# Threshold search: the count for a second candidate as a Sign with accumulator on ScalarE

**Trace summary.** One profiled execution on the slowest core, in us unless ns is written; L12 is line 12 of the kernel. 1 busy time (PEld: TensorE's weight loads), 2 busy tenths in 40 slices (PEclk: granted clock), 3 DMA queues, 4 the chain that ended last, 5 costly groups with the idle time before them and its releaser, 6 DMA issues.

```text
span 676.9 us, 12787 instructions
## 1 busy us (share of the span) xinstructions
PE 573.7 (85%) x5078; PEld 498.0 (74%) x5078; DVE 459.4 (68%) x1188; ACT 267.5 (40%) x560; POOL 154.2 (23%) x154
## 2 busy tenths in 40 slices
PE   5589999759959975779988999998796876899997
PEld 5369888648847554667877798887686756699997
DVE  3866787765867465655893678686654684997873
ACT  2325565414223457355150444453123222544441
POOL 0223322100002210000000558764050002253420
PEclk9779999678959875868999999998997987799999
DMA  8910000000010000300001700000000001122100
GB/s 301 411 64 2 2 1 2 2 1 1 1 62 2 1 1 1 80 1 1 1 1 47 326 1 1 2 1 2 1 2 1 2 1 63 62 76 112 63 1 32
DMA packets 8396, 29.43 MB, mean 43 GB/s; under 512 B 1809, under 2 KB 3473, under 8 KB 6033
## 3 DMA queue, kind: packets, MB, share of 16 engines
q1 hardware_dynamic: 8336, 28.61, 11.6%
HBM read 28.08 MB, written 0.52 MB: 42 GB/s over the span
## 4 chain that ended last, share of the span: by engine, by line
PE 61%; DVE 28%; ACT 5%; issue 4%; POOL 1%; DMA 0%; SPq 0%; DVEq 0%; ACTq 0%
PE psum L499 19%; PE psum L480 11%; PE psum L490 6%; PE psum L573 5%; PE psum L556 5%; DVE RC L1237 5%; PE psum L511 3%; PE psum L526 3%; PE psum L543 3%; PE psum L662 2%; DVE PR L1549 2%; DVE st L1128 2%; DVE Y L1143 1%; ACT RC L909 1%; DVE PR L1330 1%
## 5 line engine op out<-in xcount | busy, mean ns | idle before, releaser
L909 ACT ACTIVATE RC<-BIG,nbias 128x2048 bf16<-128x2048 uint16 x31 | 62.0, 1999 | 45.7 <-DVE nbias L1234 45.7
L1237 DVE TENSOR_SCALAR RC<-BIG,cand 128x2048 bf16<-128x2048 uint16 x93 | 66.3, 770 | 1.1
L511 PEld LDWEIGHTS psum<-onesb,RC 128*128 128x128 bf16 x1488 | 43.4, 98 | 31.3 <-issue 25.9
L511 PE MATMUL psum<-onesb,RC 128*128 128x1 bf16 x1488 | 46.7, 164 | 21.5 <-DVE RC L1237 19.6
L1670 POOL TENSOR_TENSOR QD<-FV,hmask 128x256 f32<-128x256 f32 (+1 forms) x32 | 26.7, 858 | 150.8 <-DVE FV L1524 135.2
L573 PE MATMUL psum<-KT,QD 128*128 128x256 f32 x192 | 52.8, 401 | 1.7 <-issue 1.2
L1643 DVE TENSOR_TENSOR BIG_r<-RC,BIG_r 128x512 fp32r<-128x512 f32 x32 | 44.7, 1449 | 6.5 <-ACT BIG_r L1107 6.5
L945 ACT ACTIVATE PR<-PR,nmx 128x256 f32<-128x256 f32 x64 | 32.0, 500 | 38.5 <-DVE nmx L1335 38.4
L891 ACT ACTIVATE lnv<-mv,eps 128x2 f32<-128x2 f32 x20 | 5.9, 294 | 102.4 <-DVE mv L1131 99.1
L1681 POOL TENSOR_SCALAR BIG<-ident,rinv 128x128 f32<-128x128 f32 x64 | 37.7, 602 | 29.1 <-DVE rinv L1312 28.1
L471 PE MATMUL psum<-ident,Z 128*128 128x128 f32 x64 | 12.3, 329 | 33.1 <-DVE Z L1140 22.5
(11 more groups left out here) (252 smaller groups left out, 1399.9 us busy)
## 6 DMA issues: line engine op xcount, KB each, us to landing
RA<-in_fw SPq DMA_DIRECT2D x8, 1024.0 KB, 4.8
RC<-in_ffn_w SPq DMA_DIRECT2D x2, 1024.0 KB, 11.7
RA<-in_lin_w SPq DMA_DIRECT2D x2, 1024.0 KB, 18.2
CTX<-in_ctx SPq DMA_DIRECT2D x1, 1792.0 KB, 16.3
rows<-in_rows SPq DMA_DIRECT2D x1, 1738.0 KB, 7.3
RB<-in_mask SPq DMA_DIRECT2D x2, 512.0 KB, 5.4
RC<-in_eq_w SPq DMA_DIRECT2D x1, 1024.0 KB, 4.9
RC<-in_ek_w SPq DMA_DIRECT2D x1, 1024.0 KB, 7.0
```

Source lines behind the costliest of these rows:

```text
L511: ins = pe.matmul(ps[:, q:q + 1], smask[:, q, i * P:(i + 1) * P], onesb[:], start=(i == 0), stop=(i == 15))
L909: act.activation(smask[:, 0, :], KEY[:, 0, :], ACT.Sign, bias=nbias[:], accum_out=signs[:])\
L1237: dve.tensor_scalar(smask[:, q, :], key(q, phase), cand[:, q:q + 1], None, ALU.is_lt)\
```

**Old kernel.**

| | before |
|---|---|
| median of 3 executions | 680.18 us (679.75 to 681.62) |
| profiled execution, span | 676.9 us, granted PE clock 0.897 |
| busy PE / PEld / DVE / ACT / POOL | 85% / 74% / 68% / 40% / 23% |
| the chain that ended last | PE 61%, DVE 28%, ACT 5%, issue 4%, POOL 1% |
| of it the search's lines | DVE L1237 5%, PE L511 3%, ACT L909 1% |

**Task.**

```python
def _perturb_attractive(w, scale=SCALE, sparsity=SPARSITY):
    a = jnp.abs(w)
    flat = a.ravel()
    n = flat.shape[0]
    k = max(1, int(n * sparsity / 2))
    s = jnp.sort(flat)
    thr_bot = s[k - 1]
    thr_top = s[n - k]
    tier = jnp.where(a >= thr_top, -1.0, jnp.where(a <= thr_bot, 1.0, 0.0))
    return w + scale * w * tier
...
pre = jnp.einsum('bsh,ehf->besf', x, W1s) + b1s[None, :, None, :]
act = jax.nn.gelu(pre)
y = jnp.einsum('besf,efh->besh', act, W2s) + b2s[None, :, None, :]
```

**Change tried.** The count for q = 1 moves from DVE's compare and 16 matmuls on PE to a second Sign on ACT. The tiles nbias and signs get a second column, the compares and the matmuls run for q = 2 and 3 only, and DVE waits for both Signs of a step, then converts both sums in one instruction.

```diff
-    nbias = sb("nbias", [P, 1])
-    signs = sb("signs", [P, 1])
+    nbias = sb("nbias", [P, 2])
+    signs = sb("signs", [P, 2])
...
-                for q in range(1, 4):
-                    pe.wait_ge(S("smask_ready"), 3 * s + q)
+                for q in range(2, 4):
+                    pe.wait_ge(S("smask_ready"), 2 * s + q - 1)
...
-            act.activation(smask[:, 0, :], KEY[:, 0, :], ACT.Sign, bias=nbias[:], accum_out=signs[:])\
-               .then_inc(S("signs_ready"), 1)
+            for q in range(2):
+                act.activation(smask[:, q, :], KEY[:, q, :],
+                               ACT.Sign, bias=nbias[:, q:q + 1], accum_out=signs[:, q:q + 1])\
+                   .then_inc(S("signs_ready"), 1)
...
-            dve.tensor_scalar(nbias[:], cur[:, 0:1], -1.0, 0.5 - bit(s), ALU.mult, ALU.add).then_inc(S("cand_ready"), 1)
+            dve.tensor_scalar(nbias[:], cur[:, 0:2], -1.0, 0.5 - bit(s), ALU.mult, ALU.add).then_inc(S("cand_ready"), 1)
...
-            for q in range(1, 4):
+            for q in range(2, 4):
...
-                dve.wait_ge(S("signs_ready"), s + 1)
-
-                dve.tensor_scalar(cnt[:, 0:1], signs[:], -0.5, LIN * D / P / 2, ALU.mult, ALU.add)
+                dve.wait_ge(S("signs_ready"), 2 * s + 2)
+
+                dve.tensor_scalar(cnt[:, 0:2], signs[:], -0.5, LIN * D / P / 2, ALU.mult, ALU.add)
                 ps = finished(dve, ("cnt", s))
-                dve.tensor_copy(cnt[:, 1:4], ps[:, 1:4]).then_inc(taken(("cnt", s)), 1)
+                dve.tensor_copy(cnt[:, 2:4], ps[:, 2:4]).then_inc(taken(("cnt", s)), 1)
```

**Forecast.** It took search steps to become bound by ACT's two Signs, with PE leading the chain at 61%. Stage losses 1 + 6 + 4 + 7 = 18 us, less about 1 us for saved matmuls, gave 697 us, range 689 to 704.

**After the run.** The kernel now needs 1.2% more time.

The changed kernel took 687.54 us in the median of five executions (685.37 to 696.67), the kernel before beside it 680.18 us. The ratio is 1.0121 with a 95% interval of 1.0065 to 1.0177: slower by 7.4 us. The longest execution, 696.67 us, counts as a slow one and is left out of the ratio. Timed again later it took 690.73 us (687.28 to 694.60) against 680.45 us, ratio 1.0173 (1.0117 to 1.0229). The executions of this kernel lie further apart than those of the kernel before, and the profiled one, 694.76 us with a span of 693.0 us, is among the long ones; the last part comes back to that.

What follows compares the result with a forecast made beforehand.

Steps and rivals of the forecast that it cites:

- the early steps: Early attention 1 us, late attention 6 us for four batches, rotary projections 0 because other matmuls cover the second Sign.
- the relief: DVE and PE save 0.77 us and 16 matmuls (0.4 us) a step; about 1 us counted, only where on the path.
- The step becomes ACT's: In each search step, level branches become two Signs of 4.2 us against 1.6 us on DVE; ACT ends 2 us later.
- The late steps: Retention stage: two steps fully exposed, 4 us; clean expert: three to four of five steps exposed by 2.1 us, 7 us.
- the Sign's price: Second Sign's exposed time over all stages, before subtracting saved matmuls: 1 + 6 + 4 + 7 = 18 us.
- The way to the other side: Other work covers the second Sign nearly everywhere; saved matmuls, perhaps 4 us on the path, give 676 us; chance of faster 0.03.

**Why the prediction had the direction right and the size wrong.**

The cause of the outcome: the second Sign adds 2.0 us to ACT's branch of every step, and in the retention stage and the clean expert, where DVE already waited for the first Sign, nothing covers it in most steps; in the early steps what it costs and what the relief of DVE and PE gives back cancel. With two Signs in the 10 late steps alone, and the old split in the other 21, the kernel took 689.8 us against 680.3; with two Signs in the 21 early steps alone it took 680.6. With the second Sign cut to 64 of its 2048 columns the changed kernel took 666.9 us. DVE's wait for the sums grew from 13.5 to 71.8 us.

*The step becomes ACT's.* Forecast: two Signs in a row take 4.2 us, the other branch (compares and their counting matmuls) falls to 1.6. Shown: right for ACT. A Sign takes 1994 ns in the mean, the second starts 1.99 us after the first (in one step of the clean expert at 312.90 and 310.91), with the readout of the first under it, and the sum is taken 4.1 us after the start of the first. The other branch of that step took 2.1 us, from the first compare to the last count. The Trainium skill, page "ScalarE: Activation LUTs", section "What ACT_TABLE_LOAD costs", gives about 1990 ns for an activation of 2048 columns with a bias operand; by that the trace agrees.

*The late steps.* Forecast: 4 us in retention and 7 us in the clean expert, 11 in all. Shown: right. With the late steps alone the time was 9.5 us more, and its trace lost 3.8 us in retention (from step 20 to step 25) and 6.8 us in the clean expert. Both traces of the full change lost 7.1 us in the clean expert, but only 1.5 us in retention. That smaller loss goes with the clock: in the first two steps of retention the trace of before had a granted clock of 0.90, both traces of the change 1.00. The kernel with two Signs in the early steps alone has the old split in this stage and also ran at 1.00; against it the change lost 4.1 us from step 20 to step 25 (52.34 against 48.26 us), the forecast's 4. The view by windows of these two first steps, with stretch, busy times of PE, PEld, DVE, ACT and POOL, granted PE clock, DMA share and GB/s, for before, early steps alone, and the change:

```profile
220.78:237.98 17.20, 16.67 (x130) 8.88 (x129) 7.96 (x27) 8.94 (x11) 4.37 (x4) 0.90 0.00 1
```

```profile
227.25:242.11 14.86, 14.82 (x116) 8.30 (x115) 7.43 (x26) 10.81 (x13) 4.29 (x4) 1.00 0.00 1
```

```profile
224.37:240.84 16.47, 15.75 (x103) 8.22 (x102) 7.86 (x25) 12.57 (x15) 5.54 (x4) 1.00 0.00 1
```

*The early steps.* Forecast: 1 us in early attention, 6 in late attention, 0 in the rotary projections, so 7 us up to step 20. Shown: 1 us in early attention; in late attention 3.2 and 1.9 us in the two traces of the change, and 5.8 us in the trace with the early steps alone, whose code is the same up to there; over the steps 16 to 20 of the rotary projections 1.6 us gained back; and over executions no loss that can be told from noise, 680.6 against 680.3 us with an interval of 2 us to either side. That the relief is what cancels the Sign's price there is read from the paces and from the runs of the whole kernel; no run separates the two in the early steps alone. The regular pace of late attention rose by 1.27 us per batch where 1.6 to 2 were forecast. For the rotary projections the forecast held the second Sign to be covered, which is right (with the Sign added and nothing relieved a step took 5.98 us, before 5.96), and went on that nothing would change, which is wrong: a step went from 5.96 to 5.66 us.

*The step that failed: the relief, "less about 1 us where the matmuls saved were on the path".* The forecast took the two branches of the old step for level and let DVE's and PE's relief count only where they set the pace, so it priced the shorter compares at nothing and the saved matmuls at 1 us. But the masks' branch has a second customer: PE takes its jobs in order, and its next projection or attention matmul stands behind the count of the last mask. In each step of the rotary projections the projection behind it begins 1.9 us after the compares instead of 2.55, 0.66 us earlier; 0.45 of that stay when the 16 matmuls are put back, and are the compare's. With the second Sign made short (64 of its columns) the gain came to 13.4 us over the whole kernel, 8.8 us of it with the 16 matmuls put back, hence from DVE's compare. With the second Sign added to the kernel before and nothing relieved, the time rose by 15.3 us, near the forecast's 18 for the Sign; the full change rose by 7.4 us, and by 10.3 us when timed again. So 5 to 8 us of the relief survive in the change, where 1 was forecast; this accounts for 4 to 7 of the 6 to 9.5 us by which 697 was too high. The remaining 3 us are the Sign's price, 18 against 15.3 us; they are within the noise of that run (its interval is 3.6 us to either side), and its trace was 19 us behind when the weights were perturbed. In late attention none of the relief survives in the pace (13.98 us for two steps with it, 13.97 without). In the rotary projections 0.3 us a step does. Retention and the clean expert cost 1.5 and 7.1 us with the relief, in the traces against before, and 3.0 and 8.3 us without it.

*The way to the other side.* Forecast: 676 us, if other work covered the second Sign nearly everywhere, with 4 us of matmuls on the path. Shown: it is not covered in the late steps; had it been, the gain would have been near the 13 us of the kernel with the short Sign, and not 4, since the forecast left out the compare there too.

*The clock.* It was not in the sum. Fewer matmuls on PE are not what the loss comes from: the kernel with the short Sign has as few, and ran at a mean granted clock of 0.892 against 0.897 before, while the one with the Sign added has all of them and ran at 0.886. In late attention (steps 6 to 13) the granted clock was 0.90 before, 0.76 and 0.84 in the two traces of the change, 0.86 with the Sign added, and 0.94 with the short Sign, whose matmuls are as few: it fell with the second Sign, and not with the matmuls. How much of the 7 to 10 us is PE running slower after longer waits, and how much the waits themselves, was not separated.

**What to carry to other kernels.**

When work moves from one engine to another, price both ends separately: what the receiver adds at the waits for it, and what the giver's earlier end sets free, in the same step, and in the next job of every engine that waits in order behind it. Two branches that end together are not level if one of them also gates another engine's queue. And a split need not be the same in all stages: the same edit cost nothing that can be told from noise in 21 steps and 9.5 us in the other 10, where the engine that received the work also carried the stage's own copies.

**What the runs showed of the hardware.**

The changed kernel's nine executions lie between 685.4 and 687.5 us or between 694.1 and 696.7 us, the same instructions in the same order. Of the 7.5 us between its two profiled spans, 693.0 and 685.5, 2.1 had come about when the weights were perturbed, and the rest after that, in code that the change does not touch. The view by windows, each with its stretch, busy times of PE, PEld, DVE, ACT and POOL, granted PE clock, DMA share and GB/s; first the long execution, then the short one, each stretch set to about the same place of the program:

```profile
488.00:588.00 100.00, 80.00 (x940) 74.28 (x940) 55.49 (x85) 24.62 (x44) 14.66 (x3) 0.85 0.03 11
```

```profile
486.00:586.00 100.00, 78.01 (x958) 72.28 (x959) 60.47 (x92) 27.06 (x50) 17.06 (x4) 0.89 0.04 12
```

The long one has a mean granted clock of 0.85 there, that is more time at 1.2 GHz, and gets fewer instructions done in the stretch. The clock is a term of its own in the time of a kernel whose PE waits often, and it comes out differently from execution to execution: a difference of a few microseconds between two traces has to be checked against it before it is given to the change. The Trainium skill, page "TensorE: Matmul & The Clock Gate", section "Part 1: The HAM clock gate", says that how many matmuls a kernel runs at the lower rate after its start varies from run to run, and puts the loss from this ramp at less than 1% of a typical span. Here PE drops to the lower rate again in the middle of the program (a granted clock of 0.50 in the last step of retention, in every trace), and the executions from 685.4 to 694.8 us differ by 1.4% of the time; how much of that is the clock was not measured by itself.
